# A neural-operator and two-layer token kernel on eight cores: expert products in two banks with ScalarE weighting a part, interleaved turning steps, one load later

## The chip, the cores and the metric

One Trainium2 chip, 8 cores in two dies of four. The program runs on all of them, each core on 8 of the 64 images. The metric is the device time of the slowest core, in microseconds.

## The reference, cut to what matters

```python
h = L0_tok(x)            # Fourier layers on 64x64 images, x4, then a head: one channel per pixel
h = h + L0_attn(layernorm(h))   # Q = rope(X WQ), K = rope(X WK), V = X WV; (Q K^T * decay mask) V, no softmax
h = h + L0_ffn(layernorm(h))    # 8 experts: out += we[:, None] * (gelu(x W1 + b1) W2 + b2), we nonzero for the top two
h = h + L1_attn(layernorm(h))   # q, k, v without rope; relu(masked q k^T) / row counts; ctx Wo^T
h = h + L1_ffn(layernorm(h))    # 8 experts with hidden width 64, weights of the top two, normalised
```

Each image row of 64 values is a token of width 64.

## The kernel before, in words

The order of all work is written out by hand: each engine has one list of instructions (`block.sync`, `block.gpsimd`, `block.tensor`, `block.scalar`, `block.vector`), and semaphores (`ts[...]`, `y_ps`, `ld_...`) tie the lists together. An engine that waits holds up everything behind it in its own list.

The first 167 us are the four Fourier layers and the head; TensorE does the transforms, ScalarE and VectorE split each result into a high and a low 16-bit part. In this part SP loads the weights. After layer 2 it loads three packs for the token part (`SPLITS`, L451): `split_x` (projection weights, 500 KB), `split_h` (512 KB) and `split_b` (4 KB). GpSimd waits for all of them in front of L572 to L578, where it splits them, and then works on the head's sums (L515 to L527).

The token part has 512 tokens of width 64 on each core, in 4 tiles of 128 (`TILES`) and two streams of two tiles (`STREAMS`), and runs twice (`n` = 0, 1): layer norm, attention, layer norm, gate, experts.

- **Attention**: TensorE multiplies queries and keys into `UB[s]` (and their swapped pairs into `GB[s]` for `n` = 0), then the values. For `n` = 0, VectorE multiplies both by cosine and sine ("turning", L1432) and adds the keys' half (L1435, partitions 64 to 127); GpSimd adds the queries' half (L616). For `n` = 1 ScalarE copies the queries (L1213) and VectorE the keys (L1438). Scores are L1014, one group for each stream, the masks L1444 and L1446, the context L1023. ScalarE weights the values (L1217, four copies of 128x64).
- **Fillers**: `keep_warm(n)` (L637) multiplies zeros. There are fillers in front of most waits: `WARM_ROPE` and `WARM_SHORT` in front of the scores, `WARM_SCORES` between the streams of `n` = 0, `WARM_ADD` after the first experts, `WARM_EXPERTS` in front of the output products.
- **Experts**: `hidden(k)` (L1047, L1048) into one of three banks, GELU on ScalarE (L1200, L1202), then the output product (bias L1063, product L1068 or L1075) into one of four banks (`Y_BANKS`). VectorE weights it by the gate (`weight`, L1514) and adds it to `tok` (`add`, L1526; `add_half`, L1560); GpSimd adds pairs (L597, L628). `n` = 0 has eight experts of width 64, `n` = 1 has four pairs of two experts, 128 wide. The output goes out by DMA (L455) when the sixth of the last sums is done.

```python
for k in range(RING):
    hidden(k)
pe.wait_ge(ts["lgc"], n + 1)
keep_warm(WARM_EXPERTS, Q0)
for k in range(H):
    if k + RING < H:
        hidden(k + RING)
```

In the rows, `banks_a` to `banks_d` are pairs of PSUM banks, and `s_block_diagonal`, `mode_weights` and `mode_products` are old areas that the token part uses for its own tiles.

## Time and profile before

| | |
|---|---|
| median of three runs | 216.54 us (216.17 to 216.75) |
| profiled execution, own time | 217.33 us |
| its span, slowest core (core 1) | 215.6 us |
| spans of the eight cores | 213.1 to 215.6 us |
| mean granted TensorE clock of the cores | 0.992 to 1.000 |
| busy: TensorE, VectorE, ScalarE, GpSimd | 202.0, 153.9, 122.9, 100.9 us |
| share of the chain of waits: TensorE, VectorE, ScalarE, DMA | 74%, 8%, 6%, 5% |
| output DMA issued | 213.15 us |

The profiled execution is 0.8 us above the median. The time is 1.7 us more than the span of its slowest core. Since fillers count as busy, the busy share of TensorE says little; the chain of waits and the timelines of single engines say what ends when.

### The profile page before, as it was taken

The page shows a single profiled execution, that of the slowest core. Times are in us where ns is not written, and L with a number is a line of the kernel's source. Part 1 is how long each engine was busy: PE and PEld are TensorE (multiplying, and loading weights), DVE is VectorE, ACT ScalarE, POOL GpSimd, SP SyncE. Part 2 cuts the span into 40 slices and gives each one's busy share as a digit, 9 for nine tenths or more (in the row PEclk, how much of TensorE's full clock was granted, in tenths as well). Part 3 has the DMA queues.
Part 4 walks back from the last instruction along what each step waited for, and adds up shares of the span by engine and source line. Part 5 has one row for each costly group of instructions (what it writes and reads, how often), then busy time and mean ns, then how long its engine had stood idle before and what let it go on. Part 6 is the DMA issues. An engine that isn't in the chain of part 4 may idle for free.

```text
span 215.6 us, 8754 instructions; the slowest of 8 cores (213.1 to 215.6 us)
## 1 busy us (share of the span) xinstructions
PE 202.0 (94%) x3887; PEld 138.0 (64%) x3887; DVE 153.9 (71%) x369; ACT 122.9 (57%) x251; POOL 100.9 (47%) x109
## 2 busy tenths in 40 slices
PE   8969999999999999999989999899999998999991
PEld 3659855667885566778655686775444564776480
DVE  7374749973767997377599756676985777896775
ACT  2263649873755897275598835656854712913140
POOL 9800092460493147018044680799994332553320
PEclk9996999999999999999999999999999999999999
DMA  4980005750000467000037760000000000000001
GB/s 94 279 260 8 3 0 162 224 159 5 6 3 3 146 156 245 19 6 3 3 70 219 187 169 5 3 3 3 3 3 0 0 3 0 0 5 0 0 3 24
DMA packets 5289, 13.39 MB, mean 62 GB/s; under 512 B 1189, under 2 KB 1762, under 8 KB 5252
## 3 DMA queue, kind: packets, MB, share of 16 engines
q1 hardware_dynamic: 5166, 12.74, 20.7%
q8 instruction: 31, 0.51, 1.0%
q10 hardware_dynamic: 86, 0.09, 0.4%
q14 instruction: 6, 0.05, 0.1%
HBM read 12.70 MB, written 0.13 MB: 60 GB/s over the span
## 4 chain that ended last, share of the span: by engine, by line
PE 74%; DVE 8%; ACT 6%; DMA 5%; issue 3%; POOL 1%; SPq 1%; DVEq 0%
DMA mode_weights<-in_w_modes 5%; PE banks_a L827 4%; ACT r_h L1148 4%; PE banks_d L827 4%; PE banks_b L827 4%; PE banks_c L827 3%; PE banks_a L866 3%; PE banks_b L885 3%; PE banks_b L637 3%; PE banks_b L752 2%; PE banks_c L752 2%; PE banks_b L866 2%; PE banks_c L866 2%; PE banks_d L752 2%; DVE r_l L1310 2%
## 5 line engine op out<-in xcount | busy, mean ns | idle before, releaser
L507 POOL CAST gs_h<-mode_products 128x384 f16<-128x384 f32 x15 | 7.5, 503 | 26.4 <-ACT mode_products L1154 26.4
L1124 ACT ACTIVATE s_block_diagonal<-s_spectrum 32x384 f32<-32x384 f32 x24 | 12.6, 523 | 9.2 <-DVE s_spectrum L1255 5.7
L487 POOL TENSOR_TENSOR q_full<-pack_rest,q_w_spread 128x1024 f32<-128x1024 f32 x3 | 5.8, 1928 | 25.6 <-ACT q_w_spread L1139 15.8
L509 POOL TENSOR_TENSOR gs_l<-mode_products,gs_h 128x384 f16<-128x384 f32 x15 | 15.0, 1001 | 1.2
L637 PE MATMUL banks_b<-zeros 128*128 128x512 f16 x59 | 15.0, 381 | 0.0
L587 POOL TENSOR_TENSOR s_block_diagonal<-s_block_diagonal,minus_half 128x2 f32<-128x2 f32 x8 | 5.5, 693 | 17.1 <-DVE s_block_diagonal L1380 17.1
L1186 ACT ACTIVATE s_block_diagonal<-banks_c 64x256 f16<-64x256 f32 x8 | 2.9, 376 | 17.2 <-PE banks_c L986 17.1
L1310 DVE SCALAR_TENSOR_TENSOR r_l<-banks_a,r_h 128x512 f16<-128x512 f32 x16 | 10.3, 683 | 2.7 <-ACT r_h L1148 2.6
L1310 DVE SCALAR_TENSOR_TENSOR r_l<-banks_d,r_h 128x512 f16<-128x512 f32 x16 | 10.3, 683 | 2.1 <-ACT r_h L1148 2.0
L1310 DVE SCALAR_TENSOR_TENSOR r_l<-banks_b,r_h 128x512 f16<-128x512 f32 x16 | 10.3, 683 | 1.5 <-ACT r_h L1148 1.3
L1310 DVE SCALAR_TENSOR_TENSOR r_l<-banks_c,r_h 128x512 f16<-128x512 f32 x16 | 10.3, 683 | 1.5 <-ACT r_h L1148 1.3
L1148 ACT ACTIVATE r_h<-banks_a 128x512 f16<-128x512 f32 x16 | 8.7, 595 | 3.7 <-PE banks_a L827 3.7
L1148 ACT ACTIVATE r_h<-banks_d 128x512 f16<-128x512 f32 x16 | 8.7, 604 | 3.3 <-PE banks_d L827 3.3
L1148 ACT ACTIVATE r_h<-banks_c 128x512 f16<-128x512 f32 x16 | 8.7, 604 | 1.8 <-PE banks_c L827 1.8
L1148 ACT ACTIVATE r_h<-banks_b 128x512 f16<-128x512 f32 x16 | 8.7, 604 | 1.8 <-PE banks_b L827 1.8
L827 PE MATMUL banks_b<-t_h,pack_half 32*128 32x512 f16 x64 | 9.4, 377 | 0.0
L827 PE MATMUL banks_c<-t_h,pack_half 32*128 32x512 f16 x64 | 9.4, 377 | 0.0
L1258 DVE COPY s_block_diagonal<-s_spectrum 32x384 f32<-32x384 f32 x24 | 8.7, 361 | 0.8
L637 PE MATMUL banks_d<-zeros 128*128 128x512 f16 x22 | 7.8, 452 | 0.9 <-DVE zeros L1225 0.9
L637 PEld LDWEIGHTS banks_b<-zeros 128*128 128x128 f16 x59 | 5.7, 103 | 4.6
L515 POOL TENSOR_TENSOR head_sums<-head_sums,d_spectrum 128x512 f32<-128x512 f32 x4 | 5.0, 1266 | 7.0 <-ACT d_spectrum L1144 7.0
L1200 ACT ACTIVATE mode_weights<-banks_c,pack_token 128x512 f32<-128x512 f32 x9 | 6.1, 690 | 2.5 <-PE banks_c L1048 2.5
(430 smaller groups left out, 730.5 us busy)
## 6 DMA issues: line engine op xcount, KB each, us to landing
mode_weights<-in_w_modes SPq DMA_DIRECT2D x18, 384.0 KB, 3.9
mode_weights<-in_w_modes SPq DMA_DIRECT2D x3, 768.0 KB, 10.0
head_acc<-in_x_head SPq DMA_DIRECT2D x8, 64.0 KB, 2.2
mode_weights<-in_split_h SPq DMA_DIRECT2D x1, 512.0 KB
mode_weights<-in_split_x SPq DMA_DIRECT2D x1, 500.0 KB
pack_token<-in_token SPq DMA_DIRECT2D x1, 362.0 KB, 3.2
pack_half<-in_half SPq DMA_DIRECT2D x1, 312.0 KB, 4.1
pack_last<-in_last SPq DMA_DIRECT2D x1, 256.0 KB, 3.7
```

The costliest lines, as they stand in the source:

```text
L507: P.tensor_copy(y_spectrum(t, 0, n), t.g_full[n]).then_inc(gp_high, 1)
L509: P.tensor_tensor(y_spectrum(t, 1, n), t.g_full[n], y_spectrum(t, 0, n), ALU.subtract).then_inc(gp_low, 1)
L637: mm(bank, t.zeros[:].broadcast_to((128, 128)), t.zeros[:].broadcast_to((128, COLS)), start=True, stop=True)
L752: last = mm(o[:, :, j], t.s_bd[:, g, j, 2 * x3 + p], t.modes[l % 2][:, g, j, 2 * x3 + p], start=True, stop=True)
L827: last = mm(u_banks(l, n)[i], w, t.t1[a][own, n // 2 % 2, k], start=(step == 0), stop=(step == 5))
L866: last = mm(q_banks(l)[y][64 * i:64 * i + 64], t.q[b][own, l % 2, 2 * n + i].rearrange("p m y -> p (m y)"), t.r[a][own, n, i], start=(n == ...
L885: last = mm(QB[r][64 * j:64 * j + 64], t.q_last[b][own, 2 * p + i].rearrange("p m y -> p (m y)"), t.r[a][own, 2 * p + j, i], start=(p + i ...
L1124: A(placed(t, g, k), spread(t, g, k), cp).then_inc(bd_act, 1)
L1148: A(t.r[0][:, n, h], u_banks(l, n)[h], ACT.Relu).then_inc(r_high, 1)
L1200: last = A(t.hid[:, k % HID], HID_BANKS[k % RING], ACT.Gelu, bias=bias)
L1258: V.tensor_copy(placed(t, g, k), spread(t, g, k)).then_inc(bd_dve, 1)
L1310: V.scalar_tensor_tensor(t.r[1][:, n, h], u_banks(l, n)[h], 0.0, t.r[0][:, n, h], ALU.max, ALU.subtract).then_inc(r_low, 1)
```

## The change

- The last expert of `n` = 0 and the last three pairs of `n` = 1 write the left two tiles into one bank and the right two into another. ScalarE weights the left half (copies of 128x64 with the gate as scale), VectorE the right half. The bias is multiplied in for each half.
- In `n` = 1 the filler in front of the output products is gone, the first output product comes ahead of the fourth hidden layer, and GpSimd adds the pairs 1 and 2, VectorE those of 0 (as two adds) and 3.
- VectorE's turning steps of the two streams are interleaved, and VectorE, not GpSimd, adds the queries of stream 1.
- `WARM_SCORES` goes from 2 to 1, and the two fillers in front of the second scores are gone.
- `split_h` and `split_b` are issued when `y_ps` shows the last layer's products turned; GpSimd waits for `split_x` first and for the other two behind L574.

Semaphores are declared for these. Each piece below has one line of context; blank lines are left out.

```diff
@@ -32,8 +32,8 @@
 WARM_START, WARM_FIRST, WARM_SECOND, WARM_FILL, LIFT_FILL = 6, 1, 3, 1, 1
-WARM_SHORT, WARM_TURN, WARM_EXPERTS = 2, 3, 1
-WARM_HEAD, WARM_ADD, WARM_ROPE, WARM_SCORES = 4, 12, 5, 2
+WARM_TURN, WARM_EXPERTS = 3, 1
+WARM_HEAD, WARM_ADD, WARM_ROPE, WARM_SCORES = 4, 12, 5, 1
 WARM_NORM = (3, 10, 11)
@@ -404,6 +405,10 @@
+def last_banks(k):
+    return (Y_BANKS[k], (None, T1, U0, Q0)[k])
@@ -447,11 +452,13 @@
     else:
-        for n in SPLITS:
+        sp.dma_start(t.split["split_x"], d["split_x"]).then_inc(ld_split_x, 16)
+        sp.wait_ge(y_ps, L * KYG)
+        for n in ("split_h", "split_b"):
             sp.dma_start(t.split[n], d[n]).then_inc(ld_split, 16)
-sp.wait_ge(ts["sum"], SUMS + 6)
+sp.wait_ge(ts["sum"], SUMS + 5)
 sp.dma_start(out.rearrange("(q h) x y -> (h x) q y", h=BH), t.tok[:]).then_inc(stored, 16)
@@ -568,10 +575,11 @@
 q_split_last()
-pool.wait_ge(ld_split, 48)
+pool.wait_ge(ld_split_x, 16)
 step(P.tensor_copy(t.w64_h[0:64], c["w64"]))
...
 step(P.tensor_tensor(t.w64_l[0:64], c["w64"], t.w64_h[0:64], ALU.subtract))
+pool.wait_ge(ld_split, 32)
 b2_h, b2_l = (t.b2hl[k:k + 1].rearrange("p a n -> p (a n)") for k in (0, 32))
@@ -611,9 +619,8 @@
 deviation(0)
-for s in range(STREAMS):
-    pool.wait_ge(ts["rope"], 2 * (s + 1))
-    P.tensor_tensor(t.q_t[:, SC * s:SC * s + SC], t.rope_a[0:64, SC * s:SC * s + SC], t.rope_b[0:64, SC * s:SC * s + SC], ALU.add).then_inc(ts["q"], 1)
+pool.wait_ge(ts["rope"], 2)
+P.tensor_tensor(t.q_t[:, 0:SC], t.rope_a[0:64, 0:SC], t.rope_b[0:64, 0:SC], ALU.add).then_inc(ts["q"], 1)
 deviation(1)
@@ -623,8 +630,9 @@
-for k in range(2):
+for k in (1, 2):
     pool.wait_ge(ts["prod"], E + k + 1)
+    pool.wait_ge(ts["half_weighted"], k + 1)
     P.tensor_tensor(t.prod[k][:, :, 0:D], t.prod[k][:, :, 0:D], t.prod[k][:, :, D:2 * D], ALU.add).then_inc(ts["pair"], 1)
@@ -1005,9 +1013,13 @@
 last.then_inc(ts["v"], 1)
-keep_warm(WARM_SHORT if n else WARM_ROPE)
+if n == 0:
+    keep_warm(WARM_ROPE)
 for s in range(STREAMS):
-    pe.wait_ge(ts["q"], STREAMS * n + s + 1)
+    if n == 0 and s == 1:
+        pe.wait_ge(ts["q_by_dve"], 1)
+    else:
+        pe.wait_ge(ts["q"], n + s + 1)
     pe.wait_ge(ts["k"], STREAMS * n + s + 1)
@@ -1051,6 +1063,24 @@
 pe.wait_ge(ts["lgc"], n + 1)
+if n == 1:
+    mm(Y_BANKS[0].rearrange("p (t w) -> p t w", t=TILES), t.ones[:], t.b2hl[:, n, None, 0:W].broadcast_to((128, TILES, W)), start=True, stop=False)
+    pe.wait_ge(ts["high"], base + 1)
+    for tile in range(TILES):
+        last = mm(Y_BANKS[0][:, W * tile:W * tile + W], t.hid[:, 0, 128 * tile:128 * tile + 128], c["w2_1"][:, 0:W], start=False, stop=(tile == TILES - 1))
+    last.then_inc(ts["y"], 1)
+    hidden(3)
+    for k in range(1, H):
+        pe.wait_ge(ts["high"], base + k + 1)
+        for i, done in enumerate((ts["left_half"], ts["y"])):
+            o = last_banks(k)[i][:, 0:TILES // 2 * W].rearrange("p (t w) -> p t w", t=TILES // 2)
+            mm(o, t.ones[:], t.b2hl[:, n, None, k * W:(k + 1) * W].broadcast_to((128, TILES // 2, W)), start=True, stop=False)
+            for tile in range(TILES // 2):
+                at = 128 * (TILES // 2 * i + tile)
+                last = mm(o[:, tile], t.hid[:, k, at:at + 128], c["w2_1"][:, k * W:(k + 1) * W], start=False, stop=(tile == TILES // 2 - 1))
+            last.then_inc(done, 1)
+    return
 keep_warm(WARM_EXPERTS, Q0)
@@ -1059,6 +1089,18 @@
+if n == 0 and k == E - 1:
+    for i, done in enumerate((ts["left_half"], ts["y"])):
+        o = (Q1, T0)[i][:, 0:TILES // 2 * D].rearrange("p (t w) -> p t w", t=TILES // 2)
+        pe.wait_ge(ts["high"], E - 1 + i)
+        mm(o, t.ones[:], t.b2hl[:, 0, None, D * k:D * k + D].broadcast_to((128, TILES // 2, D)), start=True, stop=False)
+        pe.wait_ge(ts["high"], E)
+        for tile in range(TILES // 2):
+            at = 128 * (TILES // 2 * i + tile)
+            last = mm(o[:, tile], t.hid[:, k % HID, at:at + 128], c["w2_0"][:, D * k:D * k + D], start=False, stop=(tile == TILES // 2 - 1))
+        last.then_inc(done, 1)
+    continue
 o = Y_BANKS[k % Y_RING][:, 0:TILES * W].rearrange("p (t w) -> p t w", t=TILES)
@@ -1218,6 +1260,23 @@
     experts(n)
+    if n == 0:
+        act.wait_ge(ts["prod"], 4)
+        act.wait_ge(ts["left_half"], 1)
+        for tile in range(TILES // 2):
+            last = A(weighted(t, 0, E - 1)[:, tile], Q1[:, D * tile:D * tile + D], cp, scale=t.wgt[:, tile, E - 1:E])
+        last.then_inc(ts["half_weighted"], 1)
+act.wait_ge(ts["prod"], E + 1)
+for k in range(1, E // 2):
+    act.wait_ge(ts["left_half"], k + 1)
+    bank = last_banks(k)[0]
+    for i in range(2):
+        for tile in range(TILES // 2):
+            last = A(t.prod[k][:, tile, D * i:D * i + D], bank[:, 2 * D * tile + D * i:2 * D * tile + D * i + D], cp, scale=t.wgt[:, tile, 2 * k + i:2 * k + i + 1])
+    last.then_inc(ts["half_weighted"], 1)
@@ -1424,18 +1483,32 @@
 layernorm(2 * n)
-for s in range(STREAMS):
+def turned_part(s, i):
     part = slice(SC * s, SC * s + SC)
-    if n == 0:
-        for i, (dst, b, table) in enumerate(((t.rope_a, UB, "rope_cos"), (t.rope_b, GB, "rope_sin"))):
-            dve.wait_ge(ts["qk"], 2 * s + i + 1)
-            V.tensor_tensor(dst[:, part].rearrange("p (b x) -> p b x", x=S), b[s][:, 0:SC].rearrange("p (b x) -> p b x", x=S),
-                            c[table][:, None, :].broadcast_to((128, 2 * ST, S)), ALU.mult).then_inc(ts["rope"], 1)
-        dve.wait_ge(ts["rope"], 2 * (s + 1))
-        V.tensor_tensor(t.k_t[:, part], t.rope_a[64:128, part], t.rope_b[64:128, part], ALU.add).then_inc(ts["k"], 1)
-    else:
+    dst, b, table = ((t.rope_a, UB, "rope_cos"), (t.rope_b, GB, "rope_sin"))[i]
+    dve.wait_ge(ts["qk"], 2 * s + i + 1)
+    V.tensor_tensor(dst[:, part].rearrange("p (b x) -> p b x", x=S), b[s][:, 0:SC].rearrange("p (b x) -> p b x", x=S),
+                    c[table][:, None, :].broadcast_to((128, 2 * ST, S)), ALU.mult).then_inc(ts["rope"], 1)
+def keys(s):
+    part = slice(SC * s, SC * s + SC)
+    dve.wait_ge(ts["rope"], 2 * (s + 1))
+    V.tensor_tensor(t.k_t[:, part], t.rope_a[64:128, part], t.rope_b[64:128, part], ALU.add).then_inc(ts["k"], 1)
+if n == 0:
+    turned_part(0, 0)
+    turned_part(0, 1)
+    turned_part(1, 0)
+    keys(0)
+    turned_part(1, 1)
+    keys(1)
+    V.tensor_tensor(t.q_t[:, SC:2 * SC], t.rope_a[0:64, SC:2 * SC], t.rope_b[0:64, SC:2 * SC], ALU.add).then_inc(ts["q_by_dve"], 1)
+else:
+    for s in range(STREAMS):
         dve.wait_ge(ts["qk"], 2 * STREAMS + s + 1)
-        V.tensor_copy(t.k_t[:, part], UB[s][64:128, 0:SC]).then_inc(ts["k"], 1)
+        V.tensor_copy(t.k_t[:, SC * s:SC * s + SC], UB[s][64:128, 0:SC]).then_inc(ts["k"], 1)
 for s in range(STREAMS):
@@ -1545,7 +1618,12 @@
 add(0, 6, 7)
-weight(0, 7)
+dve.wait_ge(ts["y"], E)
+right = slice(TILES // 2, TILES)
+V.tensor_tensor(weighted(t, 0, E - 1)[:, right], T0[:, 0:TILES // 2 * D].rearrange("p (t d) -> p t d", t=TILES // 2),
+                t.wgt[:, right, E - 1:E].broadcast_to((128, TILES // 2, D)), ALU.mult).then_inc(ts["prod"], 1)
+products[0] += 1
+dve.wait_ge(ts["half_weighted"], 1)
 add(0, 7, 8)
@@ -1560,20 +1638,30 @@
+def weight_right(k):
+    dve.wait_ge(ts["y"], E + k + 1)
+    right = slice(TILES // 2, TILES)
+    y = last_banks(k)[1][:, 0:COLS // 2].rearrange("p (t e d) -> p t e d", t=TILES // 2, e=2)
+    V.tensor_tensor(t.prod[k][:, right].rearrange("p t (e d) -> p t e d", e=2), y,
+                    t.wgt[:, right, 2 * k:2 * k + 2, None].broadcast_to(tuple(y.shape)), ALU.mult).then_inc(ts["prod"], 1)
 weight(1, 0)
-weight(1, 1)
+dve.wait_ge(ts["prod"], E + 1)
+add_half(0, 0)
+add_half(0, 1)
+weight_right(1)
+weight_right(2)
 dve.wait_ge(ts["pair"], 4)
-add_half(0, 0)
-last = weight(1, 2)
+add_half(1, 0)
+weight_right(3)
 dve.wait_ge(ts["pair"], 5)
-add_half(1, 0)
-dve.wait_ge(ts["prod"], last)
 add_half(2, 0)
-last = weight(1, 3)
-add_half(2, 1)
-dve.wait_ge(ts["prod"], last)
-for i in range(2):
-    add_half(3, i)
+dve.wait_ge(ts["prod"], E + 4)
+dve.wait_ge(ts["half_weighted"], 4)
+V.tensor_tensor(t.prod[3][:, :, 0:D], t.prod[3][:, :, 0:D], t.prod[3][:, :, D:2 * D], ALU.add).then_inc(ts["right_pair"], 1)
+dve.wait_ge(ts["right_pair"], 1)
+add_half(3, 0)
```

VectorE in the first attention, from the layer norm's last step to the masks; before (the two streams one after the other):

```order
141 L1423 TENSOR_TENSOR s_block_diagonal<-banks_c,s_block_diagonal 64x256 x2
142 L1432 TENSOR_TENSOR s_block_diagonal<-banks_d,pack_token 128x256
143 L1432 TENSOR_TENSOR s_block_diagonal<-banks_a,pack_token 128x256
144 L1435 TENSOR_TENSOR s_block_diagonal<-s_block_diagonal 64x256
145 L1432 TENSOR_TENSOR s_block_diagonal<-banks_d,pack_token 128x256
146 L1432 TENSOR_TENSOR s_block_diagonal<-banks_a,pack_token 128x256
147 L1435 TENSOR_TENSOR s_block_diagonal<-s_block_diagonal 64x256
148 L1444 TENSOR_TENSOR s_block_diagonal<-banks_d,pack_token 128x256 x2
```

and now:

```order
142 L1491 TENSOR_TENSOR s_block_diagonal<-banks_d,pack_token 128x256
143 L1491 TENSOR_TENSOR s_block_diagonal<-banks_a,pack_token 128x256
144 L1491 TENSOR_TENSOR s_block_diagonal<-banks_d,pack_token 128x256
145 L1498 TENSOR_TENSOR s_block_diagonal<-s_block_diagonal 64x256
146 L1491 TENSOR_TENSOR s_block_diagonal<-banks_a,pack_token 128x256
147 L1498 TENSOR_TENSOR s_block_diagonal<-s_block_diagonal 64x256
148 L1507 TENSOR_TENSOR s_block_diagonal<-s_block_diagonal 64x256
149 L1517 TENSOR_TENSOR s_block_diagonal<-banks_d,pack_token 128x256 x2
```

The first keys (L1435, now L1498) stand one product later, and the queries of stream 1 (L1507) are new on VectorE.

VectorE in the experts of `n` = 1, from the first weighted product to the end; before:

```order
218 L1514 TENSOR_TENSOR mode_weights<-banks_d,s_block_diagonal 128x512
219 L1514 TENSOR_TENSOR mode_weights<-banks_a,s_block_diagonal 128x512
220 L1560 TENSOR_TENSOR tok<-tok,mode_weights 128x256
221 L1514 TENSOR_TENSOR mode_weights<-banks_a,s_block_diagonal 128x512
222 L1560 TENSOR_TENSOR tok<-tok,mode_weights 128x256 x2
223 L1514 TENSOR_TENSOR mode_weights<-banks_b,s_block_diagonal 128x512
224 L1560 TENSOR_TENSOR tok<-tok,mode_weights 128x256 x3
```

and now:

```order
219 L1587 TENSOR_TENSOR mode_weights<-banks_d,s_block_diagonal 128x512
220 L1638 TENSOR_TENSOR tok<-tok,mode_weights 128x256 x2
221 L1646 TENSOR_TENSOR mode_weights<-banks_c,s_block_diagonal 128x256
222 L1646 TENSOR_TENSOR mode_weights<-banks_d,s_block_diagonal 128x256
223 L1638 TENSOR_TENSOR tok<-tok,mode_weights 128x256
224 L1646 TENSOR_TENSOR mode_weights<-banks_b,s_block_diagonal 128x256
225 L1638 TENSOR_TENSOR tok<-tok,mode_weights 128x256
226 L1662 TENSOR_TENSOR mode_weights<-mode_weights 128x4x64
227 L1638 TENSOR_TENSOR tok<-tok,mode_weights 128x256
```

Three weighted products are 256 columns wide instead of 512, and behind the last one stand two adds and a pair sum where three adds stood.

## Rows read from the trace of the kernel before

**Rows 1.** The page, busy time (us, share of the span, instructions) of TensorE.
```profile
PE 202.0 (94%) x3887; PEld 138.0 (64%) x3887; DVE 153.9 (71%) x369; ACT 122.9 (57%) x251; POOL 100.9 (47%) x109
```

**Rows 2.** The chain of waits in order of time: start, us, what.
```profile
14.61 1.94 issue
...
134.87 0.72 issue
...
164.55 2.71 PE banks_b L885 x48
...
192.17 2.62 PE banks_b L637 x12
...
196.89 0.43 PE banks_b L637 x2
```

**Rows 3.** VectorE's timeline, turning steps: start, us, line, out<-in, idle before.
```profile
173.12 0.41 DVE L1432 TENSOR_TENSOR s_block_diagonal<-banks_a,pack_token 128x256 f32<-128x256 f32 x1
173.56 0.42 DVE L1435 TENSOR_TENSOR s_block_diagonal<-s_block_diagonal 64x256 f32<-64x256 f32 x1
174.02 0.43 DVE L1432 TENSOR_TENSOR s_block_diagonal<-banks_d,pack_token 128x256 f32<-128x256 f32 x1
```

**Rows 4.** GpSimd's timeline: the queries' sums, then two operations of the first mixture.
```profile
173.61 0.96 POOL L616 TENSOR_TENSOR s_block_diagonal<-s_block_diagonal 64x256 f32<-64x256 f32 x1 [1.09 <-DVE s_block_diagonal L1432]
174.85 0.96 POOL L616 TENSOR_TENSOR s_block_diagonal<-s_block_diagonal 64x256 f32<-64x256 f32 x1 [0.28 <-DVE s_block_diagonal L1432]
...
187.73 0.73 POOL L597 TENSOR_TENSOR mode_weights<-mode_weights 128x256 f32<-128x256 f32 x1
188.46 1.16 POOL L607 TENSOR_TENSOR mode_products<-mode_weights,mode_products 128x512 f16<-128x512 f32 x1
```

**Rows 5.** VectorE's timeline, the first add of the first mixture.
```profile
188.81 1.09 DVE L1526 TENSOR_TENSOR tok<-tok,mode_weights 128x256 f32<-128x256 f32 x1
```

**Rows 6.** TensorE's timeline: filler and scores of the first attention, scores of the second.
```profile
175.29 0.61 PE L637 MATMUL banks_b<-zeros 128*128 128x512 f16 x2
175.86 0.71 PE L1014 MATMUL banks_d<-s_block_diagonal 64*128 64x128 f32 x4
...
197.25 1.16 PE L1014 MATMUL banks_d<-s_block_diagonal 64*128 64x128 f32 x8
```

**Rows 7.** Timelines of ScalarE and VectorE ahead of the second scores.
```profile
196.36 0.71 ACT L1213 ACTIVATE s_block_diagonal<-banks_d 64x256 f32<-64x256 f32 x2 [0.67 <-PE banks_d L1000]
196.97 0.90 ACT L1217 ACTIVATE s_block_diagonal<-banks_b,s_block_diagonal 128x64 f32<-128x64 f32 x4
...
196.36 0.77 DVE L1438 COPY s_block_diagonal<-banks_d 64x256 f32<-64x256 f32 x2 [0.15 <-PE banks_d L1000]
```

**Rows 8.** TensorE's timeline, first and last output product of the second mixture.
```profile
206.34 1.05 PE L1068 MATMUL banks_d<-mode_weights 128*128 128x128 f32 x8
...
209.66 1.05 PE L1068 MATMUL banks_b<-mode_weights 128*128 128x128 f32 x8
```

**Rows 9.** VectorE's timeline: expert weights, first product, last adds.
```profile
206.62 0.19 DVE L1502 TENSOR_TENSOR s_block_diagonal<-s_block_diagonal 128x32 f32<-128x32 f32 x1
207.53 0.69 DVE L1514 TENSOR_TENSOR mode_weights<-banks_d,s_block_diagonal 128x512 f32<-128x512 f32 x1 [0.72 <-PE banks_d L1068]
...
211.71 1.41 DVE L1560 TENSOR_TENSOR tok<-tok,mode_weights 128x256 f32<-128x256 f32 x3
```

**Rows 10.** Around the moved load: GpSimd, TensorE, engines' busy time 134 to 136, DMA issues.
```profile
146.85 0.61 POOL L577 CAST w_0h<-mode_weights 128x512 f16<-128x512 f32 x1
...
161.76 2.35 POOL L527 TENSOR_TENSOR head_acc<-head_acc,d_spectrum 128x1024 f32<-128x1024 f32 x1
...
139.33 1.51 PE L767 MATMUL banks_d<-pack_comb,mode_products 128*128 128x128 f16 x24
...
134.00:136.00 2.00, 1.28 (x43) 1.14 (x39) 0.95 (x4) 1.69 (x4) 0.00 (x0) 1.00 0.00 0
...
mode_weights<-in_w_modes SPq DMA_DIRECT2D x18, 384.0 KB, 3.9
```

More of the change, by code:

```diff
@@ L342, in build_program @@
         ld_token, ld_split, ld_last = sem("token_constants_loaded"), sem("token_weights_loaded"), sem("last_layer_loaded")
+        ld_split_x = sem("projection_weights_loaded")
         ld_modes = [[sem(f"mode_weights{i}_{g}_loaded") for g in range(KYG)] for i in range(2)]
@@ L365, in build_program @@
         ts = {n: sem("token_" + n) for n in ("bn_a", "bn_b", "moments", "var", "dev", "rstd", "x", "tr", "xh", "xl", "qk", "rope", "q", "k", "v", "vc", "sc", "att", "ctx", "h", "lg", "lgc",
-                                             "gate_step", "shifted", "tanh", "hid", "high", "low", "y", "prod", "pair", "sum", "memset", "inv")}
+                                             "left_half", "half_weighted", "right_pair", "q_by_dve", "gate_step", "shifted", "tanh", "hid", "high", "low", "y", "prod", "pair", "sum", "memset", "inv")}
         stored = sem("output_stored")
```

## The prediction

> **What bounds the kernel now.** I read four views. The page says that TensorE is busy for 94% of the span [rows 1]; but much of that is fillers, so the share does not tell what an edit is worth. The chain of waits does [rows 2]: in the token part, the last 45 us, it hops from engine to engine. The pieces to look at are the last head product before the token part (until 167.27), the twelve fillers in front of the third layer norm (192.17 to 194.79) and two fillers in front of the second scores (196.89, 0.43 us). Then I read each engine's timeline where the diff touches it: VectorE's turning steps [rows 3], GpSimd's sums [rows 4, 5], TensorE's scores [rows 6], what ScalarE and VectorE have ready when the second scores start [rows 7], and the last experts on TensorE and VectorE [rows 8, 9]. Last, GpSimd and the DMA around the move of 512 KB [rows 10].
>
> **Part A, turning steps and one filler less.** Now scores of stream 1 start at 175.86 [rows 6], because GpSimd's sum for stream 1 ends at 174.85 + 0.96 = 175.81 [rows 4]. The change gives that sum to VectorE, last in its list. The new list on VectorE is two turning products, the first of stream 1, keys 0, the second of stream 1, keys 1, queries 1. The first two stay where they are, the second starting at 173.12. The next can follow about 0.34 us behind (such products start that far apart at best), 173.46 to 173.88.
> Keys 0 comes next, and here is the catch. GpSimd starts queries 0 at 173.61, as before. That sum took 0.96 us, where GpSimd needs 0.73 for an add of 128x256 with VectorE out of the way [rows 4]; in the old order keys 0 (VectorE, 173.56 to 173.98, both inputs in SBUF) had started 0.05 us earlier [rows 3]. The reverse case stands in rows 5: an add of VectorE with both inputs in SBUF, issued at 188.81, took 1.09 us, where its like take 0.42, and ended at 189.90, 0.28 us after GpSimd's operation of 188.46 + 1.16 = 189.62. So whoever starts first is finished first. By the Trainium skill ("SBUF — State Buffer", SBUF: two separate sides) VectorE and GpSimd share a pair of ports under an exclusive lock, which a VectorE operation with two SBUF inputs needs; the trace agrees (1.09 us against 0.42). That rule speaks against this edit.
> In the new order keys 0 wants to start at 173.9, when GpSimd is at work from 173.61 to 173.61 + 0.73 = 174.34. I let keys 0 end at 174.34 + 0.28 = 174.62. A product behind such a sum of 64 partitions starts 0.04 after its end (174.02 behind 173.98, [rows 3]): second product of stream 1 174.66 to 175.09, keys 1 175.12 to 175.54, queries 1 175.58 to 176.00, scores of stream 1 at 176.05. That is **0.19 us later** than 175.86, and everything behind follows. Bounds: without the blocking keys 0 ends at 174.3 and queries 1 at 175.7, a gain of 0.1; with starts 0.34 apart throughout, the floor is the end of the one filler that is left (175.29 + 2 x 0.21 now, one less is 175.50, [rows 6]), a gain of 0.36. The other end is a GpSimd sum of 0.96 as now: 0.42 lost. I take the loss of 0.19, since rows 4 and 5 show the blocking both ways. The filler removed is worth nothing by itself: it ends ahead of the wait.
>
> **Part B, the eighth expert of the first mixture in two halves.** VectorE's product shrinks from 128x256 to 128x128, some 0.13 us. But the chain then runs through TensorE's twelve fillers [rows 2], which start when TensorE has finished the experts; its columns are the same (two bias products of 128 columns for one of 256). ScalarE's two copies end before VectorE gets there. Worth 0; if the fillers were not the last wait, 0.13.
>
> **Part C, no fillers in front of the second scores.** The two fillers are 0.43 us of the chain [rows 2], and scores start at 197.25 [rows 6]. What they need is earlier: ScalarE's two copies of the queries and VectorE's two of the keys start at 196.36; two take 0.71 and 0.77, so the first keys are there at about 196.36 + 0.42 = 196.78 [rows 7]. Scores can start at 196.83: **0.42 us gained**. The next thing that could be late is ScalarE's weighted values, 196.97 + 0.90 = 197.87, needed at 198.48 - 0.42 = 198.06 (behind 197.25 + 1.16, [rows 6, 7]): covered by 0.2 us. If scores had to wait for both streams' copies, they would start at 196.36 + 0.77 = 197.13, and the gain is 0.12.
>
> **Part D, the last four experts.** TensorE first. Now hidden layer, filler, another hidden layer, then the first output product at 206.34 [rows 8]. The change takes out the filler (0.21) and puts the fourth hidden layer (2 x 0.215) behind that product: it starts 0.65 earlier and is done at 206.34 + 1.05 - 0.65 = 206.74. The expert weights are ready at 206.62 + 0.19 = 206.81, so VectorE's product runs from about 206.85 to 207.54 (0.69, [rows 9]), and both of its adds follow until 208.45 (1.41 us for three, [rows 9]). TensorE's output products take 1.11 us each (209.66 less 206.34, over three, [rows 8]), and the same in halves, from 207.01: right halves are done at 208.3, 209.4 and 210.5, left halves 0.55 before them.
> ScalarE weights a left half in four copies of 128x64; four such took 0.90 [rows 7]. It keeps step with 1.11 per expert and ends at 209.96 + 0.95 = 210.9. VectorE's right halves are 128x256 from PSUM, 0.42 each, at 208.34, 209.45 and 210.56. GpSimd adds the pair of expert 1 by 209.7 (0.73, [rows 4]) and that of expert 2 by 210.8, as it must let VectorE's add at 209.8 pass. VectorE then has three operations left, each 0.42: add of expert 2 from 210.9, the pair of expert 3 from 211.25 (it needs ScalarE's 210.9), the last add from 211.7. End at 212.15, now 211.71 + 1.41 = 213.12 [rows 9]: **0.97 us gained**. Bounds: if ScalarE needed 0.33 us for each copy (ScalarE's pair in rows 7 takes 0.71, 0.35 each), it would take 1.3 an expert, end at 211.8, and the gain would shrink to 0.3. With no wait for GpSimd it is 1.1.
>
> **Part E, 512 KB later.** SP now waits until TensorE has turned the last layer's products (139.33 + 1.51 = 140.84, [rows 10]) and then issues 512 KB and 4 KB. 384 KB land in 3.9 us [rows 10]; I put 512 KB at 4.5, so until 146. GpSimd wants them at 146.85 [rows 10]. If they were late, GpSimd's queue behind them ends at 161.76 + 2.35 = 164.11, and VectorE uses its result no earlier than 167.27, the end of TensorE's last head product [rows 2]: 3 us of cover. Worth 0.
>
> **Sum.** -0.42 - 0.97 + 0.19 = -1.20 us. The profiled execution took 217.33 us with a span of 215.6, so it would take 216.1; it lies 0.8 above the median of the three runs. From the median, 216.54 - 1.20 = **215.3 us**. A measurement of this kernel tells some 0.3% (0.65 us) from no change: faster begins below 215.9.
>
> **The rivals.**
> 1. VectorE and GpSimd don't block each other in the turning part, and A gains 0.1 to 0.36. Against it stand rows 4 and 5; for it, that blocking there is inferred from one add and two sums. It gives 216.54 - 0.42 - 0.97 - 0.25 = 214.9.
> 2. ScalarE is the last engine at the end: D is worth 0.3, the whole 0.5 to 0.6: 216.0. For it: twelve copies where it had nothing to do. Against it: 0.90 for four.
> 3. The DMA that is moved was what held TensorE up at 134.87 (0.72 us of "issue", [rows 2]). That would give 215.3 - 0.7 = 214.6. Against it: from 134 to 136 no data moved at all [rows 10], and the old transfers were long in.
> 4. Slower: the 512 KB now run beside the last layer's products and delay TensorE's own instructions. The place would be 143 to 148; the price is what such a hold-up cost at the start, 1.94 us at 14.61 [rows 2], right behind the first loads; two of them, or one and a lost ScalarE race, outweigh the 1.20. One gives 215.3 + 1.9 = 217.2, just at the bound of slower. It decides once the 512 KB still fill the queues when the next block of instructions is asked for, about 146. By the Trainium skill ("Runtime: NRT & Kernel Launch", Instruction fetch mechanics) instructions come in blocks over a DMA queue of their own and the crossing is mostly hidden; by that rule the price would be nothing, while "issue" of 1.94 in the chain shows that it need not be.
>
> **How the numbers follow.** My sum 0.60; rival 1 0.17; rival 2 0.11; rival 3 0.05; rival 4 0.04; the rest, 0.03, is no change for a reason I don't see. Adding the bounds, the best is 0.42 + 1.1 + 0.36 = 1.9, or 214.6, and 0.3 less with some of rival 3; the worst without rival 4 is 0.12 + 0.3 - 0.42 = 0, or 216.5. The range is 214.4 to 216.2. Faster: 0.60 + 0.17 + 0.05 and half of rival 2, 0.87. Same 0.10, slower 0.03.
>
> **What would show it.** In the new profile: GpSimd's one sum of queries at 0.7 us, keys 0 on VectorE lasting 0.6 to 0.8 instead of 0.42, and scores of stream 1 1.4 us behind those of stream 0 (now 1.21). Second scores right behind the copies, with no filler. In the last part VectorE's last add ends 5.4 us after the expert weights are ready (now 6.3), ScalarE's last copy ends when VectorE's last right half does. At 134 to 150 no new idle of TensorE. I am wrong if keys 0 takes 0.42, if four copies take over 1.1 us, or if "issue" appears behind 141.

## The result, and the profile after

| | before | changed |
|---|---|---|
| median of 12 runs each, taken together | 217.02 us | 216.22 us (215.11 to 217.18) |
| ratio changed / before, 95% interval | | **0.9955**, 0.9933 to 0.9977 |
| profiled execution: own time, span, slowest core | shown above | 216.18 us, 214.4, core 4 |
| end of the last head product (slowest core) | 167.27 us | 167.28 us |
| from there to the end of VectorE's last add | 45.85 us | 44.71 us |

The changed kernel is faster by 0.45% (0.2 to 0.7%), about 1.0 us; 1.20 us had been forecast. The medians of these runs are 0.8 apart. The forecast of 215.3 us was counted from 216.54, the median of three runs of the kernel before; in the twelve runs here that kernel has 217.02. So it is the ratio that compares with the forecast: 0.9955 of 216.54 is 215.6 us, inside the range of 214.4 to 216.2, while the changed kernel's own median, 216.22, lies at its upper edge. One run of the kernel before, at 223.38 us, was disturbed, and the ratio leaves it out.

The last row is the ruler for all that follows. Within one execution, the eight cores reach the end of the last head product at times up to 3.2 us apart (164.51 to 167.73 in swap_copies, 165.16 to 167.28 in the changed kernel). From there to the last add they agree within 0.04 us, in every kernel measured here. So the token part tells edits of 0.05 us apart, where whole times need many runs to tell 0.5 us. I call this length **the tail**: 45.85 before, 44.71 now, a gain of 1.14. Each tail is read from one profiled execution. That it repeats from one to the next is shown by two kernels below whose token part is the same, the changed one and e_undone: 44.71 and 44.70. On the two slowest cores the head product ends at the same time, so that their time axes compare directly.

The chain of waits of the changed kernel, slowest core, in order of time:
```profile
14.65 1.94 issue
...
135.15 0.45 issue
149.42 0.44 issue
...
164.56 2.71 PE banks_b L893 x48
...
173.91 0.72 DVE s_block_diagonal L1498
...
192.41 2.62 PE banks_b L645 x12
...
197.18 0.69 PE banks_d L1026 x4
```
The two fillers ahead of the second scores have left the chain [rows 2]. The keys of stream 0 on VectorE (L1498) stand in it with 0.72 us: the blocking between VectorE and GpSimd that part A was costed by. "issue" near 135 and at 149 remains; the chain of the kernel before has both as well, 0.72 at 134.87 [rows 2] and
```profile
149.42 0.44 issue
```

VectorE's timeline, turning steps of the changed kernel; then GpSimd's and TensorE's there:
```profile
173.46 0.42 DVE L1491 TENSOR_TENSOR s_block_diagonal<-banks_d,pack_token 128x256 f32<-128x256 f32 x1
173.91 0.72 DVE L1498 TENSOR_TENSOR s_block_diagonal<-s_block_diagonal 64x256 f32<-64x256 f32 x1
174.66 0.42 DVE L1491 TENSOR_TENSOR s_block_diagonal<-banks_a,pack_token 128x256 f32<-128x256 f32 x1
175.12 0.42 DVE L1498 TENSOR_TENSOR s_block_diagonal<-s_block_diagonal 64x256 f32<-64x256 f32 x1
175.57 0.42 DVE L1507 TENSOR_TENSOR s_block_diagonal<-s_block_diagonal 64x256 f32<-64x256 f32 x1
```
```profile
173.63 0.72 POOL L623 TENSOR_TENSOR s_block_diagonal<-s_block_diagonal 64x256 f32<-64x256 f32 x1 [1.09 <-DVE s_block_diagonal L1491]
```
```profile
174.78 0.68 PE L1026 MATMUL banks_d<-s_block_diagonal 64*128 64x128 f32 x4
175.39 0.39 PE L645 MATMUL banks_b<-zeros 128*128 128x512 f16 x1
176.04 0.71 PE L1026 MATMUL banks_d<-s_block_diagonal 64*128 64x128 f32 x4 [0.26 <-DVE s_block_diagonal L1507]
```
GpSimd's sum ends at 174.35 and keys 0 at 174.63, 0.28 us behind it: less than the 0.42 that such a sum takes by itself. The scores of stream 1 start at 176.04, where they had started at 175.86 [rows 6]. The product of 173.46, one of whose inputs is in a bank, kept its 0.42 us although GpSimd ran beside it; only the sum with both inputs in SBUF was held.

The last part: TensorE's first output product and the first half of the next, then VectorE, ScalarE and GpSimd in the changed kernel:
```profile
205.59 1.05 PE L1071 MATMUL banks_d<-mode_weights 128*128 128x128 f32 x8
...
207.03 0.61 PE L1081 MATMUL banks_a<-mode_weights 128*128 128x128 f32 x4
```
```profile
206.53 0.19 DVE L1575 TENSOR_TENSOR s_block_diagonal<-s_block_diagonal 128x32 f32<-128x32 f32 x1
206.78 0.69 DVE L1587 TENSOR_TENSOR mode_weights<-banks_d,s_block_diagonal 128x512 f32<-128x512 f32 x1
207.51 0.88 DVE L1638 TENSOR_TENSOR tok<-tok,mode_weights 128x256 f32<-128x256 f32 x2
...
209.34 0.42 DVE L1646 TENSOR_TENSOR mode_weights<-banks_d,s_block_diagonal 128x256 f32<-128x256 f32 x1 [0.61 <-PE banks_d L1081]
...
210.45 0.42 DVE L1646 TENSOR_TENSOR mode_weights<-banks_b,s_block_diagonal 128x256 f32<-128x256 f32 x1 [0.35 <-PE banks_b L1081]
...
211.58 0.42 DVE L1638 TENSOR_TENSOR tok<-tok,mode_weights 128x256 f32<-128x256 f32 x1
```
```profile
207.73 1.98 ACT L1278 ACTIVATE mode_weights<-banks_a,s_block_diagonal 128x64 f32<-128x64 f32 x8
209.90 0.93 ACT L1278 ACTIVATE mode_weights<-banks_b,s_block_diagonal 128x64 f32<-128x64 f32 x4 [0.18 <-PE banks_b L1081]
```
```profile
208.81 0.73 POOL L636 TENSOR_TENSOR mode_weights<-mode_weights 128x256 f32<-128x256 f32 x1 [5.42 <-DVE mode_weights L1646]
209.86 0.82 POOL L636 TENSOR_TENSOR mode_weights<-mode_weights 128x256 f32<-128x256 f32 x1 [0.32 <-DVE mode_weights L1646]
```
VectorE starts its first product right behind the expert weights (it had waited 0.72 us for TensorE, [rows 9]), waits for TensorE twice more (0.61 and 0.35) and ends at 212.00 instead of 213.12. ScalarE's last four copies end at 210.83, before the operation that needs them.

### The profile page after: what moved, and what is told of

Same layout as the page of the kernel before. It is cut to its first block, busy times and chain, and to the rows that moved or that the text cites. A ratio compares the mean times of both kernels' runs of the same rounds, so it can differ in the third digit from the quotient of the medians.

```text
span 214.4 us, 8775 instructions; the slowest of 8 cores (212.3 to 214.4 us)
## 1 busy us (share of the span) xinstructions
PE 201.1 (94%) x3887; PEld 137.9 (64%) x3887; DVE 153.7 (72%) x370; ACT 126.1 (59%) x265; POOL 99.7 (46%) x108
## 4 chain that ended last, share of the span: by engine, by line
PE 77%; DVE 11%; ACT 6%; issue 3%; POOL 1%; DVEq 0%
PE banks_a L835 4%; ACT r_h L1190 4%; PE banks_d L835 4%; PE banks_b L835 4%; PE banks_c L835 3%; PE banks_a L874 3%; PE banks_b L893 3%; PE banks_b L760 3%; PE banks_d L645 2%; PE banks_c L760 2%; PE banks_b L874 2%; PE banks_c L874 2%; PE banks_d L760 2%; DVE r_l L1369 2%; PE banks_a L860 2%
## 5 line engine op out<-in xcount | busy, mean ns | idle before, releaser
L645 PE MATMUL banks_b<-zeros 128*128 128x512 f16 x55 | 13.8, 381 | 0.0
```

The source lines that it names most:

```text
L645: mm(bank, t.zeros[:].broadcast_to((128, 128)), t.zeros[:].broadcast_to((128, COLS)), start=True, stop=True)
```

## The experiments

Tails, the same on all eight cores within 0.04 us. The two columns ahead of it are the starts of the scores of stream 1 (first attention) and of the second scores, counted from the end of the last head product. Each ratio was measured against runs of the kernel before made along with it; where there is none, only the trace is used:

| kernel | scores s1 | second scores | tail | ratio to before (95%) |
|---|---|---|---|---|
| before | 8.59 | 29.98 | 45.85 | 1 |
| changed | 8.76 | 29.89 | 44.71 | 0.9955 (0.9933 to 0.9977) |
| a_alone | 8.76 | 30.15 | 46.01 | 1.0004 (0.9986 to 1.0021) |
| a_undone | 8.59 | 29.72 | 44.54 | 0.9946 (0.9926 to 0.9965) |
| q_last | 8.46 | 29.59 | 44.40 | 0.9957 (0.9940 to 0.9974) |
| q_last_fewer | 8.46 | 29.45 | 44.27 | 0.9949 (0.9930 to 0.9967) |
| b_undone_fewer | 8.46 | 29.54 | 44.35 | |
| c_undone | 8.76 | 30.20 | 45.04 | |
| c_values_between | 8.76 | 29.89 | 45.61 | |
| d_no_scalar | 8.76 | 29.88 | 45.34 | |
| d_no_reorder | 8.76 | 29.89 | 45.30 | |
| e_undone | 8.76 | 29.89 | 44.70 | 0.9941 (0.9921 to 0.9960) |
| k_first | 8.56 | 29.47 | 44.29 | 0.9922 (0.9897 to 0.9947) |
| swap_copies | 8.47 | 29.41 | 44.29 | 0.9925 (0.9899 to 0.9950) |

**Part A alone (a_alone).** The kernel before, with
```
-for s in range(STREAMS): products 0 and 1 of s, keys of s      (VectorE)
+turned_part(0, 0); turned_part(0, 1); turned_part(1, 0); keys(0); turned_part(1, 1); keys(1); queries 1
```
and GpSimd left with queries 0, one filler for two.

> The kernel before with part A alone: VectorE's turning steps interleaved, queries of stream 1 summed by VectorE last, one filler fewer. Theory (GpSimd's sum and VectorE's keys 0, both with two inputs in SBUF, shut each other out): keys 0 lasts about 0.72 us, GpSimd's one sum about 0.72, the scores of stream 1 start 0.18 us later than in the kernel before (1.38 to 1.42 us behind the scores of stream 0, where it was 1.21), and all that follows is as before but later: time of the kernel before plus 0.2 us, a ratio of 1.001. Rival (no shutting out, keys 0 lasts 0.42): 0.1 to 0.36 us faster than before, a ratio of 0.998 to 0.9995. Times alone cannot tell these for sure; the durations and the starts in the trace can.

Tail +0.16, scores of stream 1 +0.17, keys 0 and GpSimd's sum 0.72 each. The scores of stream 1 start 1.27 behind those of stream 0, not 1.38 to 1.42, since those of stream 0 come 0.11 later too. The ratio of 1.0004 alone would tell nothing. So part A costs time: rival 1 of the prediction is out.

**Part A undone (a_undone).** The changed kernel with the old order, both sums on GpSimd, two fillers.

> The changed kernel with part A taken back: old turning order, both sums of queries on GpSimd, two fillers. Theory: keys 0 lasts 0.42 us again, GpSimd's sums 0.96 us each, the scores of stream 1 start 1.21 us behind those of stream 0, 0.18 us earlier than in the changed kernel, and from the end of the last head product to the last add it is 0.1 to 0.2 us shorter than there (44.72 us): 44.5 to 44.6. Rival (part A gains, as its order looks made for): 0.1 to 0.3 us longer, 44.8 to 45.0.

Tail 44.54, 0.17 shorter; keys 0 is 0.42 again and GpSimd's sums 0.96. Adding and removing part A give the same 0.16 to 0.17.

**Queries last, old order of the streams (q_last).** The changed kernel with
```
-turned_part(0, 0); turned_part(0, 1); turned_part(1, 0); keys(0); turned_part(1, 1); keys(1)
+for s in range(STREAMS): turned_part(s, 0); turned_part(s, 1); keys(s)
```

> The changed kernel with the turning steps of VectorE back in the order of the streams (products and keys of stream 0, products and keys of stream 1), but queries of stream 1 still summed by VectorE behind them. Theory: keys 0 now starts a moment before GpSimd's one sum, as in the kernel before, so keys 0 lasts 0.42 us and GpSimd's sum 0.96 (it is not what the scores of stream 1 wait for). Queries 1 end near 175.7 us on the time axis of the kernel before, and the scores of stream 1 start 0.1 us earlier than there and 0.3 us earlier than in the changed kernel; last head product to last add 44.4 us where the changed kernel has 44.7. Rival (what counts in part A is only which engine does the sum of stream 1, not the order): the same start as in the changed kernel.

VectorE's timeline and GpSimd's in this kernel (the head product ended at 165.90):
```profile
172.20 0.42 DVE L1498 TENSOR_TENSOR s_block_diagonal<-s_block_diagonal 64x256 f32<-64x256 f32 x1
172.65 0.42 DVE L1491 TENSOR_TENSOR s_block_diagonal<-banks_d,pack_token 128x256 f32<-128x256 f32 x1
...
173.89 0.42 DVE L1505 TENSOR_TENSOR s_block_diagonal<-s_block_diagonal 64x256 f32<-64x256 f32 x1
```
```profile
172.24 0.96 POOL L623 TENSOR_TENSOR s_block_diagonal<-s_block_diagonal 64x256 f32<-64x256 f32 x1 [1.09 <-DVE s_block_diagonal L1491]
```
Keys 0 starts 0.04 ahead of GpSimd's sum and is not held; the sum is (0.96), but the scores of stream 1 don't wait for it. The tail is 0.31 shorter than in the changed kernel, with the same instructions on the same engines in another order: it is the collision that part A pays for. Against a_undone it is 0.14 shorter, so queries 1 on VectorE (with one filler less), without the new order, would have been a gain.

**One filler less in front of the third layer norm (q_last_fewer).** `WARM_ADD` 12 to 11.

> As the one with queries 1 last and the old order, with eleven fillers instead of twelve in front of the third layer norm's product. The twelve end at 194.88 in the changed kernel and what the product behind them needs is ready at about 194.66, so one filler of 0.22 us is over what is needed: 0.1 to 0.2 us faster than with twelve, last head product to last add 44.2 to 44.3 us. Rival (the input then is the last wait, or the granted clock falls): no gain, or a granted clock under 1.00 in the rows behind.

Tail 44.27, another 0.13, less than the filler's 0.22: the layer norm's input is now the last wait. The granted clock stays at 1.00 in the stretch behind. In the token part this beats the changed kernel by 0.44 us; the whole times (0.9949 and 0.9955) don't tell the two apart.

**The eighth expert whole (b_undone_fewer).** q_last_fewer without part B.
```
-halves of expert 7: two bias products, two copies of ScalarE, VectorE 128x128
+weight(0, 7)
```

> As the kernel with queries 1 last and eleven fillers, but with the eighth expert of the first mixture whole again (one product, one pass of VectorE). With twelve fillers part B cost 0.06 us, since TensorE's fillers were the last wait. With eleven the third layer norm's input is the last wait. Theory: the halves now gain what they take off VectorE's last product, so without them the last add comes 0.1 to 0.15 us later, 44.37 to 44.42 us behind the last head product (44.27 with them). Rival (part B is a small cost of TensorE everywhere): 44.21.

Tail 44.35: with eleven fillers the halves gain 0.08, a little less than thought. With twelve they had cost 0.06: the fillers start 24.97 behind the head product in the changed kernel (192.25) and 24.91 in a_alone, whose part A is the same.

**Fillers back (c_undone).** `if n == 0: keep_warm(WARM_ROPE)` becomes `keep_warm(2 if n else WARM_ROPE)`.

> The changed kernel with the two fillers back in front of the second scores, which was predicted to be worth 0.42 us. Theory: the scores start when the two fillers end, as before, 0.31 to 0.43 us later than in the changed kernel, so 30.2 to 30.3 us behind the last head product (there 29.89) and the last add at 45.0 to 45.15 (there 44.71). Rival (the fillers were hidden behind the copies of keys and queries): the same start within 0.05.

Tail +0.33, start +0.31. TensorE's timeline in this kernel:
```profile
196.98 0.60 PE L645 MATMUL banks_b<-zeros 128*128 128x512 f16 x2
197.51 1.16 PE L1025 MATMUL banks_d<-s_block_diagonal 64*128 64x128 f32 x8
```
Part C is worth 0.33, not 0.42.

**Why not 0.42 (c_values_between).** TensorE's `values()` of the second attention, behind the scores of stream 0 instead of ahead of them.

> The changed kernel with the eight small products of the values, in the second attention, issued behind the scores of stream 0 instead of ahead of them. In the changed kernel the second scores start 0.16 us after VectorE's first copy of the keys ends, where 0.05 was assumed; the last of the values' products ends 0.05 before the scores start. Theory (the values' products hold the scores): the scores start 0.05 to 0.12 us earlier, 29.77 to 29.84 us behind the last head product (29.89 there). Rival (the copies are the last wait, and the gap is what the hand-over to TensorE takes): 29.89. The end comes later in both cases, by 0.2 to 0.6 us, since ScalarE's weighted values come later.

The scores start at 29.89 all the same: the rival holds, the copies are the last wait. The end moves 0.90 us, more than I put, since ScalarE's weighted values start 1.0 us later (30.95 instead of 29.94 behind the head product). ScalarE's and VectorE's copies in the changed kernel, and the scores behind them:
```profile
196.60 0.71 ACT L1255 ACTIVATE s_block_diagonal<-banks_d 64x256 f32<-64x256 f32 x2 [0.67 <-PE banks_d L1008]
```
```profile
196.60 0.77 DVE L1511 COPY s_block_diagonal<-banks_d 64x256 f32<-64x256 f32 x2 [0.16 <-PE banks_d L1008]
```
```profile
197.18 1.13 PE L1026 MATMUL banks_d<-s_block_diagonal 64*128 64x128 f32 x8
```
VectorE's first copy ends at 197.02, 0.16 ahead of the scores. I had put 0.05, from scores that started 0.05 behind the queries.

**The order of the two waits (k_first)**, and **which engine copies which (swap_copies)**, both on q_last_fewer:
```
-wait for the queries, then for the keys
+wait for the keys, then for the queries
```
```
-A(t.q_t[...], UB[s][0:64, 0:SC], cp)      V.tensor_copy(t.k_t[...], UB[s][64:128, 0:SC])
+A(t.k_t[...], UB[s][64:128, 0:SC], cp)    V.tensor_copy(t.q_t[...], UB[s][0:64, 0:SC])
```

> As the kernel with queries 1 last and eleven fillers, but TensorE waits for the keys first and then for the queries, ahead of each group of scores (queries first, keys second there). In the traces the scores start 0.05 us behind the queries where these are last, and 0.15 us behind the keys where these are last (first scores of the changed kernel, and its second scores). Theory 1 (the order of the two waits makes the difference): the second scores start 0.1 us earlier, 29.35 us behind the last head product where it was 29.45, the first scores of stream 0, where the queries are last, up to 0.1 later than 7.38, and the last add at 44.17 to 44.2 instead of 44.27. Theory 2 (the order of the waits is nothing): 29.45 and 44.27.

> As the kernel with queries 1 last and eleven fillers, but in the second attention ScalarE copies the keys and VectorE the queries. ScalarE's copy ends 0.05 us ahead of VectorE's (0.37 against 0.42 us long), so now the queries are last by 0.05. Theory 2 (keys are the stationary operand, which TensorE loads 0.03 us ahead of the product, and need 0.15 us from their end to the scores; queries need 0.05): the second scores start at 29.39, 0.06 us earlier, set by the keys, and the last add is at 44.21. Theory 1 (order of the waits, queries first): queries are last now and start the scores 0.05 behind, 29.34, last add 44.16. Rival (the gap belongs to the copies from the banks, whoever makes them): 29.45, 44.27.

k_first, copies of the keys and the scores behind them (the head product ended at 165.45):
```profile
194.40 0.77 DVE L1509 COPY s_block_diagonal<-banks_d 64x256 f32<-64x256 f32 x2 [0.15 <-PE banks_d L1008]
```
```profile
194.92 1.13 PE L1026 MATMUL banks_d<-s_block_diagonal 64*128 64x128 f32 x8
```
With the keys waited for first, the scores of the first attention, where the queries come last, start later: stream 0 at 7.45 instead of 7.38, stream 1 at 8.56 instead of 8.46. In the second attention the keys come last, and there the hand-over gets shorter: the scores start 0.09 to 0.10 us behind the end of the first copy of the keys, where it was 0.14 to 0.16, on all eight cores of both kernels. The start of the scores hides this (29.47 instead of 29.45), since the copies begin 0.07 later (28.95 instead of 28.88), which is what the first attention lost. So the theory that the order is nothing fails, and theory 1 holds in its direction in all three places: the operand that comes last is better waited for first. It had put 0.1 for the second scores and no delay of what is ahead of them; 0.05 and 0.07 is what the traces show.

With the copies swapped the queries are last, by about 0.04, and are waited for first, so theory 1 wants a gap of 0.05 behind them. It is 0.10 to 0.11, which is 0.14 to 0.15 behind the keys, as theory 2 of that run has it; the scores start 0.04 earlier (0.06 was said), but the tail is 0.02 longer. So the order of the waits is a part of the 0.16 us, and what makes up the rest stays open. The ratios of these two look better than that of q_last_fewer, but were measured apart from it, and the intervals overlap; their tails say they are no faster.

**Part D without ScalarE (d_no_scalar).** VectorE weights the left halves too:
```
-ScalarE: twelve copies of 128x64, scale from the weights
+VectorE: weight_left(1), weight_right(1), weight_left(2), ... (three products of 128x256 more)
```

> The changed kernel with VectorE weighting the left halves of pairs 1 to 3 as well; ScalarE has no part in it, the order of TensorE stays. Theory (D's gain of 1.0 us is some 0.65 from TensorE's earlier first product and the rest from ScalarE's twelve copies, which take three products of 0.42 off VectorE): VectorE is the last engine at the end, with three more products of 0.42 less about 0.35 us of waits that they fill; last head product to last add 45.4 to 45.8 us (changed kernel 44.71). Rival (ScalarE's part is off the path, the order of TensorE does it all): within 0.1 of 44.7.

Tail +0.63, just under the range that I gave. ScalarE's share of the work is on the path.

**Part D without the new order of TensorE (d_no_reorder).**
```
+keep_warm(WARM_EXPERTS, Q0)
+hidden(3)
 (first output product of the second mixture)
-hidden(3)
```

> The changed kernel with one filler and the fourth hidden layer ahead of the first output product again, all else as changed. TensorE's first output product of the second mixture then starts 0.65 us later, its right halves end 0.2 to 0.65 later (a hidden layer of 0.43 no longer stands between first and second). Theory: last head product to last add 0.2 to 0.3 us longer, 44.9 to 45.0. Rival 1 (VectorE's own work is the bound, TensorE has slack): 44.71. Rival 2 (TensorE's start sets all): plus 0.65, 45.36.

Tail +0.59. My 0.2 to 0.3 missed. TensorE's last product starts at 209.67, which is 42.73 behind the head product's end (166.94), against 42.53 in the changed kernel: 0.20, as expected. The rest is on VectorE and GpSimd of this kernel:
```profile
207.08 0.69 DVE L1587 TENSOR_TENSOR mode_weights<-banks_d,s_block_diagonal 128x512 f32<-128x512 f32 x1 [0.72 <-PE banks_d L1072]
...
209.86 0.93 DVE L1638 TENSOR_TENSOR tok<-tok,mode_weights 128x256 f32<-128x256 f32 x1 [0.24 <-POOL mode_weights L636]
```
```profile
209.10 1.41 POOL L636 TENSOR_TENSOR mode_weights<-mode_weights 128x256 f32<-128x256 f32 x2 [6.07 <-DVE mode_weights L1646]
```
VectorE's start, 0.64 later, brings its add of expert 1 to 209.86, when GpSimd's second pair is at work until 210.51. The add takes 0.93 instead of 0.41 and ends 0.28 behind it, just as in rows 5. In the changed kernel GpSimd's second pair started 0.18 behind the add, and only that pair was stretched (0.82). So +0.59 is close to rival 2's 0.65, but not by its mechanism: TensorE's start is passed on to VectorE, and a collision fills up what slack there was. d_no_scalar has the same collision:
```profile
209.39 0.95 DVE L1628 TENSOR_TENSOR tok<-tok,mode_weights 128x256 f32<-128x256 f32 x1
```
so that some 0.5 of its 0.63 stands in one stretched add. This share is read from the timelines; no run takes the collision out of either kernel. The two do not simply add up.

**Part E undone (e_undone).** The changed kernel without `sp.wait_ge(y_ps, L * KYG)`.

> The changed kernel with the 512 KB and 4 KB issued at once again, behind the projection weights, without SP's wait for the last layer's products. Theory (the move is worth nothing, both ways): last head product to last add 44.71 us as in the changed kernel, TensorE's issue stall of 0.45 to 1.0 us near 134 still there on most cores, none behind 141 in either kernel that this one lacks, and a ratio to the kernel before of 0.9955, as the changed kernel had, within 0.002. Rival (the moved transfer was what held TensorE up near 134): this one has longer stalls there than the changed kernel and is some 0.3 to 0.7 us slower, a ratio of 0.997 to 0.999. Second rival (the moved transfer costs time at its new place): this one is faster than the changed kernel by that, a ratio under 0.993.

Same tail; ratio 0.9941, where the changed kernel, measured apart from it, had 0.9955: no difference within the intervals. The page's row of GB/s, in 40 slices of 5.36 us, of the changed kernel and of this one:
```profile
GB/s 93 249 294 10 3 0 159 218 148 28 3 6 3 120 176 215 58 6 3 3 13 246 199 90 6 3 102 3 3 3 0 0 0 3 0 5 0 0 3 24
```
```profile
GB/s 99 287 171 89 3 2 207 221 121 3 6 3 3 141 205 212 12 6 3 3 48 235 189 177 5 3 3 3 3 3 0 0 0 3 0 5 0 0 3 25
```
The load did move: 102 GB/s in the slice from 139 to 145, and 90 instead of 177 three slices before. TensorE's chain has the same stalls without the move:
```profile
134.29 0.99 issue
149.11 0.44 issue
```
Over the eight cores the stall near 134 is 0.45 to 0.99 in both kernels (one core of the changed kernel shows none), so rivals 3 and 4 are out.

## Why the prediction was right, and where it was off

| part | predicted | measured on the tail | by |
|---|---|---|---|
| A, turning order | +0.19 | +0.16 to +0.17 | a_alone, a_undone |
| B, halves of expert 7 | 0 | +0.06 | fillers' start against a_alone |
| C, no fillers | -0.42 | -0.33 | c_undone |
| D, last experts | -0.97 | -1.03 | second scores to last add: 15.87 before, 14.84 in c_undone |
| E, 512 KB later | 0 | 0 | e_undone |
| sum | -1.20 | -1.14 | 45.85 to 44.71 |

D's value can be read by itself: c_undone has all of D and, like the kernel before, the two fillers in front of the second scores. With A, B and C it makes up the 1.14 within 0.01.

**A** held in its mechanism: keys 0 was said to last 0.6 to 0.8 and took 0.72, and scores of stream 1 start 1.26 behind those of stream 0, not 1.4. That marker was off since the scores of stream 0 came later too, by 0.11: they need keys 0, which end at 174.63, and the prediction left that out. By the Trainium skill ("SBUF — State Buffer", SBUF: two separate sides) the two engines exclude each other on a shared pair of ports. The trace agrees: keys 0, with two inputs in SBUF, took 0.72 us against the 0.42 of q_last, where only the order differs.

**B** was off by 0.06: "its columns are the same" holds, but in two groups with a bias product each they took 0.06 longer. Why was not taken apart. With eleven fillers, where the layer norm's input is the last wait, the halves gained 0.08; the prediction had 0.13 for that case.

**C** was mis-sized by 0.09. The step that failed is the hand-over from the copies: 0.05 us assumed, 0.16 measured. The two fillers did stand in the way and the copies were the next wait, as said; the start of the scores moved 0.31.

**D** was right within 0.06, and so was its working. Its times stand on the axis of the kernel before, and in the changed kernel A, B and C together bring the expert weights 0.09 us earlier (206.72 instead of 206.81). With 0.09 added to the measured times, the first adds end at 208.48 (said 208.45), the last copy of ScalarE at 210.92 (210.9), the last add at 212.09 (212.15). The last add ends 5.28 us behind the expert weights, where it was 6.31. The price per four copies, the hinge of rival 2, was 0.93, so that rival is out. That GpSimd "must let VectorE's add pass" is what happened, at a price of 0.09: its second pair took 0.82 instead of 0.73.

**E** was right. The marker "issue behind 141", though, was badly put: the chain of the kernel before had it already, 0.44 at 149.42; only a new or longer one would have counted. There is none. Rival 4 has a slip as well: a hold-up of 1.94 us outweighs the gain of 1.20 by itself; it needs no second one.

The whole came out at about 1.0 us (0.9955 of 217.02), and the tail at 1.14. The difference is within what the interval leaves (0.5 to 1.45). It was partly luck that the sum came so close: the misses of A (0.02 to 0.03), C (0.09) and D (0.06) and the 0.06 of B have different signs. The range ended at 216.2, although the worst case added up to 216.5, without a reason given.

## What to carry to other kernels

Before work is moved from GpSimd to VectorE, or put in another order on it, look at which sums with both inputs in SBUF then overlap GpSimd's. In these traces the one that starts first keeps its time. VectorE's, where it was second, ended 0.28 us behind GpSimd's; GpSimd's, where it was second by 0.04, took 0.96 us instead of 0.72. So the sum that the next step waits for should start just ahead of the other engine's, or behind its end. Where cores drift apart by 2 us ahead of the part that was edited, measure from a landmark that all cores share; there 0.05 us can be told. Price an edit together with what it shifts: a start 0.64 us later cost 0.59, by a collision that the sum of durations did not show.

## What the runs showed of the hardware that was not expected

- VectorE's sum of 128x256 beside two of GpSimd's back to back: 0.93 and 0.95 us, against 0.41 alone, while GpSimd's two took 1.41 and 1.43 for both, no more than alone (0.73 one). GpSimd's sum that started behind keys 0 by 0.04 took 0.96, against 0.72.
- The scores started 0.05 us behind their last operand in one place and 0.16 in another, and swapping the order of two waits moved the first scores by 0.07 to 0.10 us and brought the second ones 0.05 us closer to their last operand.
- A stall of TensorE of 0.6 to 2.5 us near 14, for which the profile shows no wait, is in the chain of one to four of the eight cores in every kernel here, on changing cores. Both slowest cores, core 1 before and core 4 in the changed kernel, have it with 1.94 us: most of a gain of 1.14 can drown in it in a single execution.
